# Products of zeros between the first products of data, and a longer warm-up on zeros

## The edit

The warm-up has four products of zeros in place of two. Between the matmuls of `VO` stand products of zeros, 128 columns wide and in plain fp32 (`rest`): block 1 has 11 of them, block 2 has 7, block 3 has 3, and block 0 none. The load of Wk is four loads of 256 KB with a semaphore each, in place of one of 1 MB, and stands behind the first two tiles of tokens in the list of loads; their parts are made in that order too, and the first product of K waits for the parts of Wk chunk by chunk.

```diff
--- before.py
+++ after.py
@@ -46,7 +46,9 @@
 WV, WO = 0, 1
 
 HALVES = slice(0, D // 2), slice(D // 2, D)
-WARM = 2
+WARM = 4
+
+REST = (0, 1, 2, 3)
 
 
 FED = (None,) * 7 + (0, 1, 2, None, 3, 4, None, 5, 6)
@@ -75,9 +77,9 @@
 
     for m in range(CH):
         step("VO", m)
+    step("X", 0)
     for c in range(CH):
         step("WK", c)
-    step("X", 0)
     step("X", 1)
     step("X", 2)
 
@@ -342,8 +344,9 @@
             ksum_psum k_recip_raw k_recip_ready""".split()
         S = {name: sem(name) for name in names}
         vo_loaded = [sem(f"vo_loaded{m}") for m in range(CH)]
-        wk_loaded, wq_loaded, ffn_loaded, ab_loaded, bo_loaded = (
-            sem(f"{n}_loaded") for n in ("wk", "wq", "ffn", "ab", "bo"))
+        wk_loaded = [sem(f"wk_loaded{c}") for c in range(CH)]
+        wq_loaded, ffn_loaded, ab_loaded, bo_loaded = (
+            sem(f"{n}_loaded") for n in ("wq", "ffn", "ab", "bo"))
         xt_loaded = [sem(f"xt_loaded{k}") for k in range(len(XT_LOADS))]
         x_loaded = [sem(f"x_loaded{t}") for t in range(TILES)]
         stored = sem("stored")
@@ -377,8 +380,9 @@
 
                 for m in range(CH):
                     vo(m)
-                sp.dma_start(wk32, Wk.rearrange("(c p) n -> p c n", p=P)).then_inc(wk_loaded, 16)
                 xt(0)
+                for c in range(CH):
+                    sp.dma_start(wk32[:, c, :], Wk[chunk(c), :]).then_inc(wk_loaded[c], 16)
                 xt(1)
                 xt(2)
                 xt(3)
@@ -512,7 +516,7 @@
                     nc.scalar.activation(vop[:, m, w, HI, :], vo32[:, m, w, :], copy).then_inc(S["vop_high"], 1)
 
             def WK(c):
-                act.wait_ge(wk_loaded, 16)
+                act.wait_ge(wk_loaded[c], 16)
                 nc.scalar.activation(wk[:, HI, c, :], wk32[:, c, :], copy).then_inc(S["wk_high"], 1)
 
             def X(t):
@@ -881,6 +885,10 @@
                 for _ in range(WARM):
                     mm(TURN[0][:, 0:3 * P], kmax[:, 0:P], kmax[:, 0:3 * P], start=True, stop=True)
 
+            def rest():
+
+                mm(TURN[0][:, 0:P], kmax[:, 0:P], kmax[:, 0:P], start=True, stop=True)
+
             def VO(m):
                 if m == 0:
                     warm()
@@ -893,17 +901,26 @@
                 for c in range(CH):
                     high, low = vop[:, m, WV, HI, chunk(c)], vop[:, m, WV, LO, chunk(c)]
                     mm(SUMS[c][:, :], high, vop[:, m, WO, HI, :], start=False, stop=False)
+                    if REST[m] == 1:
+                        rest()
                     mm(SUMS[c][:, :], high, vop[:, m, WO, LO, :], start=False, stop=False)
+                    if REST[m] <= 2:
+                        rest()
                     last = mm(SUMS[c][:, :], low, vop[:, m, WO, HI, :], start=False, stop=m == CH - 1)
+                    if c < CH - 1:
+                        rest()
                 last.then_inc(S["vo_psum"], 1)
 
             def K(t):
-                if t == 0:
-                    pe.wait_ge(S["wk_low"], CH)
+                def pieces_there(c):
+                    if t == 0:
+                        pe.wait_ge(S["wk_low"], c + 1)
+
                 pe.wait_ge(S["xt_low"], t + 1)
                 if t >= 2:
                     pe.wait_ge(S["k_stored"], t - 1)
-                product(PROJ[t % 2][:, :], from_xp(t), lambda piece, c: wk[:, piece, c, :]).then_inc(S["k_psum"], 1)
+                product(PROJ[t % 2][:, :], from_xp(t), lambda piece, c: wk[:, piece, c, :], pieces_there
+                        ).then_inc(S["k_psum"], 1)
 
             def KT():
                 pe.wait_ge(S["k_max"], TILES)
```

## The program it belongs to

```python
# x: (8, 2048, 512); every weight matrix: (512, 512)
q = softmax(x @ Wq, axis=-1)              # over the features
k = softmax(x @ Wk, axis=-2)              # over the tokens
v = x @ Wv
ctx = einsum('bnd,bne->bde', k, v) * scale
y = einsum('bnd,bde->bne', q, ctx) / 512
x = layernorm(x + y @ Wo + bo)
w = simulate_quantize_int4(kernel)
x = layernorm(x + (x @ w + bias) + (x @ a) @ b)
```

## The kernel as it stood

| What | before |
|---|---|
| time, median of 3 runs | 279.34 us |
| time of the profiled execution | 279.81 us |
| its span, slowest core (core 6) | 277.5 us |
| spans of the 8 cores | 274.7 to 277.5 us |
| mean granted clock of TensorE, 8 cores | 0.882 to 0.889 |
| TensorE matmul busy | 268.8 us, 97% |
| VectorE / ScalarE / GpSimd busy | 65% / 44% / 30% |
| core 6, granted clock from 165 to 170 us | 0.81 |
| core 6, granted clock from 175 to 180 us | 1.00 |

### Its profile

The page is one execution under the profiler, slowest core; times in us unless marked ns, Lnnn a source line. Parts: engine busy times, 40 slices in busy tenths (PEclk is TensorE's granted clock), DMA queues, the critical chain, the costliest instruction groups (busy, mean ns, idle before and its releaser), DMA issues.

```text
span 277.5 us, 3417 instructions; the slowest of 8 cores (274.7 to 277.5 us)
## 1 busy us (share of the span) xinstructions
PE 268.8 (97%) x1097; PEld 219.1 (79%) x1097; DVE 179.4 (65%) x336; ACT 122.0 (44%) x217; POOL 83.3 (30%) x146
## 2 busy tenths in 40 slices
PE   6999999999999999999999999999999999999991
PEld 2588888888888888888888888888888888887781
DVE  0554667694347687456744645776778878888784
ACT  1463555342374466535642412254333536355622
POOL 1000024000033133213220000113565587667942
PEclk9988888888888888888888888999999999999997
DMA  7999995221003223212121020255636645553533
GB/s 173 256 341 311 302 311 179 75 77 39 2 0 95 58 76 125 64 41 76 38 75 39 2 77 0 76 168 164 200 124 182 178 146 163 160 173 129 190 115 114
DMA packets 32369, 35.48 MB, mean 128 GB/s; under 512 B 3328, under 2 KB 19840, under 8 KB 32352
## 3 DMA queue, kind: packets, MB, share of 16 engines
q1 hardware_dynamic: 27744, 26.88, 34.0%
q10 hardware_dynamic: 4608, 8.39, 8.0%
HBM read 22.68 MB, written 12.58 MB: 127 GB/s over the span
## 4 chain that ended last, share of the span: by engine, by line
PE 76%; DVE 7%; POOL 5%; DMA 4%; issue 3%; ACT 3%; SPq 1%; ACTq 0%; POOLq 0%; DVEq 0%
PE bank L870 16%; PE bank L871 16%; PE bank L872 16%; PE bank L936 6%; PE bank L934 6%; PE bank L935 6%; PE bank L1006 3%; PE bank L890 2%; POOL xp L474 2%; DVE moments L805 2%; DMA keys<-in_WvTo 2%; DVE x_turned L736 1%; DMA turned<-x_turned 1%; POOL stats L481 1%; ACT rows L619 1%
## 5 line engine op out<-in xcount | busy, mean ns | idle before, releaser
L464 POOL TENSOR_TENSOR keys<-keys,kmax 128x512 f32<-128x512 f32 x16 | 20.6, 1288 | 70.3 <-DVE xnp L639 28.8
L1006 PE MATMUL bank<-wk,xp 128*128 128x512 f32 (+1 forms) x136 | 32.2, 379 | 0.0
L1006 PEld LDWEIGHTS bank<-wk,xp 128*128 128x128 f32 x136 | 24.4, 188 | 4.9
L872 PE MATMUL bank<-wk,xp 128*128 128x512 f32 x64 | 27.7, 433 | 0.0
L870 PE MATMUL bank<-wk,xp 128*128 128x512 f32 x64 | 27.7, 433 | 0.0
L871 PE MATMUL bank<-wk,xp 128*128 128x512 f32 x64 | 27.7, 433 | 0.0
L870 PE MATMUL bank<-wq,xp 128*128 128x512 f32 x64 | 27.3, 427 | 0.0
L619 ACT ACTIVATE rows<-rows,stats 128x512 f32<-128x512 f32 x16 | 13.1, 816 | 32.0 <-POOL stats L486 31.4
L871 PE MATMUL bank<-wq,xp 128*128 128x512 f32 x64 | 27.1, 423 | 0.0
L872 PE MATMUL bank<-wq,xp 128*128 128x512 f32 x64 | 27.0, 423 | 0.0
L568 ACT ACTIVATE exp_q<-bank,q_negmax 128x512 f32<-128x512 f32 x16 | 10.9, 683 | 34.3 <-DVE q_negmax L732 31.7
(11 more groups left out here) (125 smaller groups left out, 578.3 us busy)
## 6 DMA issues: line engine op xcount, KB each, us to landing
rows<-in_x SPq DMA_DIRECT2D x16, 256.0 KB, 7.3
turned<-ffn ACTq DMA_DIRECT2D x16, 256.0 KB, 2.0
ffn<-turned SPq DMA_DIRECT2D x64, 64.0 KB, 2.2
turned<-x_turned ACTq DMA_DIRECT2D x16, 256.0 KB, 2.9
keys<-turned SPq DMA_DIRECT2D x64, 64.0 KB, 2.5
out_dram<-rows SPq DMA_DIRECT2D x16, 256.0 KB, 2.5
rows<-in_xT SPq DMA_DIRECT2D x3, 1024.0 KB, 17.7
keys<-in_WvTo SPq DMA_DIRECT2D x4, 512.0 KB, 7.7
```

Source lines behind the costliest of these rows:

```text
L464: tt(keys[:, j, :], keys[:, j, :], kshift[:, :], ALU.subtract).then_inc(S["k_shifted"], 1)
L872: last = mm(bank, left(LO, c), right(HI, c), start=False, stop=c == CH - 1)
L1006: mm(bank[:, part], xp[:, t, piece, chunk(c)], ffn[:, HI, c, part], start=c == 0 and piece == HI, stop=False)
```

## Timing with the edit

Run time went up by 1.8%.

The kernel after the change takes 284.27 us (median of 5 runs, 284.12 to 284.57) against 279.39 us before (median of 5, 279.11 to 280.41): a ratio of 1.018, 95% interval 1.0162 to 1.0198. It is slower by 4.9 us. The profiled execution of after took 284.22 us, its slowest core (core 5) spans 281.9 us, and all eight cores have a mean granted clock of 0.886 to 0.890, as before.

What follows compares the result with a forecast made beforehand. The prediction took TensorE to bound the kernel: 279.3 us before, less 21.6 for the clock, plus 1.3 for the warm-up and 11.5 for the zeros between products, gave 270.5 us, range 264 to 291 us.

Steps and rivals of the forecast that it cites:

- TensorE bounds the kernel and its pitch hangs on the granted clock: Whole kernel: matmuls busy 97% of the span; time is their number times a pitch of 0.227 or about 0.262 us.
- a ramp of zeros ahead of the dense products keeps the clock from falling: Blocks 1 to 3: products of zeros make the jump to dense data gradual, so the low clock's 21.6 us come back.
- The forecast's way to the other side: Fall still comes on at least one core, behind block 3 or with K: about 291 us; chance of slower 0.28.
- the jump to dense products of data: At about 14 us on one core, going from few plain products to dense data products stands ahead of the fall.
- the longer warm-up merely costs 1.3 us of waiting: Warm-up: two more products of zeros take 2.6 us, about 1.3 fall into the wait for first weights, 1.3 are paid.
- The price of the zeros: Between the blocks: 21 products of zeros at 0.43 to 0.68 us each cost 9 to 14 us.
- the moved loads cost nothing: Load of Wk moved in the list of loads: no cost, since K starts behind the moved loads.
- What the clock is worth: From about 14 to 174 us: without the low clock, 160 us shrink by 0.135, giving back 21.6 us.

## Looking back

### Why the prediction was wrong

The prediction was faster, 270.5 us; the kernel became slower, 284.27 against 279.39 us. The main cause is that the 21 products of zeros between the products of data cost TensorE some 5 us and kept no clock: with them taken out the kernel took 279.11 us, with them 284.19 on another chip, and in both nearly every core ran at a granted clock of 0.81 from about 10 us on (15 of 16 pairs of cores without them, 16 of 16 with them).

- **That TensorE bounds the kernel and its pitch hangs on the granted clock** was right. In a run with eight products in the warm-up and no zeros between the blocks, cores 0 to 3 kept a mean clock of 0.993 to 0.997 and spanned 256.5 to 257.7 us, cores 4 to 7 had 0.886 to 0.891 and spanned 277.2 to 278.3.
- **That a ramp of zeros ahead of the dense products keeps the clock from falling** is the step that failed. The ramp stands behind block 0 of Wv times Wo, plain fp32 products of data without any zeros between them, and behind the longer warm-up these make the fall near certain. On core 3 the clock fell at 9.8 us, when that core had done block 0 alone and its first product of zeros between data was still to come at 10.24 us (core 2, which fell with it, had begun block 1 at 8.9 us). With block 0 on zeros and no ramp at all the low clock took only 6 of 48 pairs of cores, and the executions without it took 258.1 to 259.6 us; with block 0 on data and no ramp it took 15 of 16 pairs, on another chip. Block 0 on zeros with the ramp had none in one run of four pairs, so whether a ramp would help behind a quiet block 0 is not shown. The forecast's way to the other side had the fall come behind block 3 or with K; it came as block 1 began.
- **That the cause is the jump to dense products of data** was too simple. It had been read from core 6 alone, of the pair that fell last; over the cores of the kernel before the fall comes at 10.5 to 14.5 us. With 64 products of zeros in the warm-up, data came at once in full at 45 us and the clock stayed at 1.00 (296.67 us). With the kernel before held until its first loads had landed, 16 of 16 pairs kept a mean of 0.993 to 0.999. These are five runs. As far as they show, the fall also hangs on what is there in the first microseconds, while the loads run and the other engines split the weights; which of these it needs is not separated.
- **That the longer warm-up merely costs 1.3 us of waiting** missed both of its effects. It lets block 0 run at 0.43 us for a half product in place of 0.85, so on the slowest core of each trace block 1 began 1.3 us earlier (9.98 against 11.25 us), although block 0 started later. And it makes the fall near certain: the kernel before with four warm-up products in place of two had all of 16 pairs at the low clock and took 279.41 us, where beside it only 9 of 28 pairs of the kernel before had it. On the chip of the measured result this changed nothing, since the kernel before took 279 to 280 us there in every run, the time of a low clock; on a chip where the kernel before also has executions of 259 us, the change can lose 25 us.
- **The price of the zeros**, 9 to 14 us, was too high: 0.265 us each, 5.6 us in the trace and 5.1 us in the times. It had been worked out from loads of 0.34 us and halves of 0.64 us in the warm-up, where TensorE was still at its slow pace; behind it a load takes 0.19 to 0.22 us. So the other side, priced at about 291 us (its own terms, 279.3 + 1.3 + 11.5, make 292), came in at 284.
- **That the moved loads cost nothing** held as far as the runs show: with four products in the warm-up and no zeros between the blocks the kernel took 279.11 us with them and 279.41 without, on two chips.
- **What the clock is worth**, 21.6 us, was about right: 279.1 us with all but one pair at the low clock, against about 259 us without it when block 0 is on zeros, makes 20 us.

The Trainium skill, page "TensorE: Matmul & The Clock Gate", section "Seeing it yourself", tells of a peak-current limit that takes the clock of a whole die to 13/16 under dense products of data on three of its cores, is not tripped by zeros, and holds while the load lasts. 13/16 is the 0.81 of these traces, and the run on 64 products of zeros agrees about zeros. On the rest the runs decide otherwise: pairs of cores fell alone, the clock came back after 160 to 163 us under the same load, and in four runs eight cores with dense data from some 44 to 48 us on never lost it.

What stays open is why the longer warm-up makes the fall so likely. It both sets the pace of block 0 and makes all cores begin it together (5.8 to 6.7 us, against 4.2 to 6.4 before, when each waited for its own load). With eight warm-up products the pace was quick on all cores, which began block 0 at 8.1 to 9.6 us, and 13 of 24 pairs fell: the pace alone does not decide. The chip has a part too: the kernel before took 279.11 to 280.41 us in 5 of 5 executions on the chip of the measured result (all 8 cores low in the profiled one), while of 27 on three others 10 had no pair low and none had all four.

### What to carry to other kernels

Before a ramp is put in front of a fall of the clock, look on every core what ran in the 5 us ahead of the fall: here a block of products without a ramp stood ahead of the first product of the ramp. Filler on the engine that bounds the kernel is paid in full, 0.265 us a product here, and has to be weighed against a fall that may be chance: run the kernel often and on more than one chip, and count by core how many executions have the low clock. Where dense work must start beside the first loads, starting it later may win the clock, but here some 37 us of waiting (block 0 at 40 to 43 us in place of 4 to 6) cost more than the 20 us that the clock gave back, and the kernel took 294.61 us.

### What the runs showed that was not expected

- The low clock comes by pairs of cores, not by chip or by die: in an execution of the kernel before of 277.35 us cores 6 and 7 alone had a mean clock of 0.89 and spanned 274.9 us, and the other six, at 0.99 or more, 254.3 to 256.5 us.
- In the traces it lasts about as long whichever stage runs: 160 us in before, where it came back with the first product of A, 163 us in after, where M still ran; behind it TensorE was busy without a gap at a clock of 1.00 from 190 to 250 us. It can last longer: in an execution of the kernel before of 291.30 us cores 4 to 7 had a mean clock of 0.813 to 0.818, low for nearly all of it. No trace shows what made it so.
- The same kernel takes about 259 or about 278 us from one execution to the next: of 27 executions of the kernel before on three other chips 10 lay between 258.8 and 260.0 us.
